# Attention and ternary FFN on 8 cores: quantizing on GpSimd alone, paced casts, packed side work

**Trace summary.** One profiled execution on the slowest core, in us unless ns is written; L12 is line 12 of the kernel. 1 busy time (PEld: TensorE's weight loads), 2 busy tenths in 40 slices (PEclk: granted clock), 3 DMA queues, 4 the chain that ended last, 5 costly groups with the idle time before them and its releaser, 6 DMA issues.

```text
span 1177.8 us, 14482 instructions; the slowest of 8 cores (1161.1 to 1177.8 us)
## 1 busy us (share of the span) xinstructions
PE 949.6 (81%) x4836; PEld 381.9 (32%) x4836; DVE 540.9 (46%) x688; ACT 615.7 (52%) x471; POOL 239.2 (20%) x277
## 2 busy tenths in 40 slices
PE   2384687975873999587899789899898999999990
PEld 1141233321321333232333233333333444444440
DVE  1041567564747773344645533134463425733125
ACT  0282587883772999465778667666666200012000
POOL 1010000754202002566500006000000510006004
PEclk9697699997986999798999889999999999999996
DMA  9929765678402661766501102321111262213211
GB/s 147 198 43 159 225 216 198 205 256 283 123 1 74 235 218 55 271 218 214 200 29 36 45 28 98 135 81 46 36 55 36 72 237 86 72 55 116 99 36 72
DMA packets 48935, 147.42 MB, mean 125 GB/s; under 512 B 6624, under 2 KB 6624, under 8 KB 46816
## 3 DMA queue, kind: packets, MB, share of 16 engines
q1 hardware_dynamic: 34128, 85.66, 22.6%
q0 software_dynamic: 14736, 60.83, 19.0%
HBM read 141.22 MB, written 18.87 MB: 136 GB/s over the span
## 4 chain that ended last, share of the span: by engine, by line
PE 53%; DMA 18%; DVE 12%; ACT 6%; issue 5%; POOL 4%; DVEq 0%; POOLq 0%; ACTq 0%; SPq 0%
PE gps L522 14%; PE gps L536 14%; DMA qld<-w2P 7%; PE pvO L602 5%; DMA qin<-w1P 5%; PE spsP L576 4%; PE pvD L608 4%; PE gps L494 3%; ACT Pst L673 3%; DMA wv_bf<-wvP 3%; PE gps L511 2%; PE spsP L584 2%; POOL qld L404 2%; DVE den_sb L694 2%; ACT Tst L658 2%
## 5 line engine op out<-in xcount | busy, mean ns | idle before, releaser
L658 ACT ACTIVATE Tst<-spsP 128x1024 f32<-128x1024 f32 x288 | 281.0, 1023 | 184.7 <-PE spsP L576 116.9
L673 ACT ACTIVATE Pst<-Tst,cm 128x3072 bf16<-128x3072 f32 x96 | 274.0, 2854 | 13.3 <-PE pvD L608 0.9
L522 PE MATMUL gps<-QT,ring 128*128 128x512 bf16 x1024 | 238.4, 390 | 33.8 <-DVE QT L754 25.1
L536 PE MATMUL gps<-hT,ring 128*128 128x512 bf16 x1024 | 234.3, 386 | 14.9 <-DVE hT L794 9.7
L522 PEld LDWEIGHTS gps<-QT,ring 128*128 128x128 fp8e4 x1024 | 98.7, 100 | 168.9 <-issue 64.3
L576 PE MATMUL spsP<-QT,KT 64*128 64x512 bf16 x576 | 105.8, 399 | 55.2 <-ACT Tst L658 51.7
L536 PEld LDWEIGHTS gps<-hT,ring 128*128 128x128 fp8e4 x1024 | 98.2, 99 | 146.2 <-issue 37.9
L602 PE MATMUL pvO<-Pst,Vv 128*64 128x512 bf16 x576 | 121.3, 413 | 22.9 <-DVE QT L696 22.7
L644 ACT ACTIVATE hT<-gps,b_sb 128x512 bf16<-128x512 f32 x67 | 45.8, 683 | 170.8 <-PE gps L522 170.6
L608 PE MATMUL pvD<-Pst,vrep 128*64 128x512 bf16 x576 | 119.7, 407 | 0.0
L794 DVE TENSOR_SCALAR hT<-gps,b_sb 128x512 bf16<-128x512 f32 x61 | 45.5, 746 | 154.4 <-PE gps L522 154.4
(11 more groups left out here) (72 smaller groups left out, 694.0 us busy)
## 6 DMA issues: line engine op xcount, KB each, us to landing
qin<-w1P SPq DMA_DIRECT2D x32, 512.0 KB, 7.4
qld<-w1P POOLq DMA_DIRECT2D x32, 512.0 KB, 5.4
qin<-w2P SPq DMA_DIRECT2D x32, 512.0 KB, 5.5
ring<-w1q SPq DMA_DIRECT2D x64, 256.0 KB, 2.6
qld<-w2P POOLq DMA_DIRECT2D x32, 512.0 KB, 5.4
ring<-w2q SPq DMA_DIRECT2D x64, 256.0 KB, 2.7
ring<-wob SPq DMA_DIRECT2D x32, 256.0 KB, 3.7
xb<-xP POOLq DMA_DIRECT2D x6, 1024.0 KB, 22.1
```

What stands on the lines that cost most here:

```text
L522: mm = tensor.matmul(out[:, :], weight(tile, (fc % 2) * 8 + dc), QT_r[:, k, dc, :], start=(dc == 0), stop=(dc == DCH - 1))
L536: mm = tensor.matmul(out[:, :], weight(tile, fc % 16), hT[:, fc * 512:(fc + 1) * 512], start=(fc == 0), stop=(fc == NFC - 1))
L658: scalar.activation(Tst[:, (T % 3) * 1024:(T % 3 + 1) * 1024], spsP[T % 2][:, :], AF.Tanh, scale=1.0 / 240.0).then_inc(sem["tanh"], 1)
L673: scalar.activation(Pst[c % 2][:, :], Tst[:, :], AF.Exp, bias=cm30[:, :], scale=30.0).then_inc(sem["expd"], 1)
```

**Old kernel.**

| | before |
|---|---|
| median time (3 runs) | 1181.52 us |
| profiled execution: time | 1179.37 us |
| profiled execution: span of the slowest core (core 7) | 1177.8 us |
| spans of all cores | 1161.1 to 1177.8 us |
| TensorE busy | 949.6 us (81%) |
| ScalarE busy | 615.7 us (52%) |
| VectorE busy | 540.9 us (46%) |
| GpSimd busy | 239.2 us (20%) |
| moved by DMA | 147.42 MB, mean 125 GB/s |

**Task.**

```python
def _layernorm(x, axis=-1, eps=1e-5):
    m = jnp.mean(x, axis=axis, keepdims=True)
    v = jnp.var(x, axis=axis, keepdims=True)
    return (x - m) / jnp.sqrt(v + eps)

# attention: 16 heads, 4 key/value heads, D = 64, window 1024, softcap 30
q = (x @ Wq.T); k = (x @ Wk.T); v = (x @ Wv.T)
scores = einsum('bqhd,bkhd->bhqk', q, k) * SCALE
scores = SOFTCAP * jnp.tanh(scores / SOFTCAP)
mask = (j <= i) & (j > i - WINDOW)
p = softmax(where(mask, scores, NEG)); attn = (p @ v) @ Wo.T
# FFN, with both weights made ternary
def _quantize(W):
    gamma = jnp.mean(jnp.abs(W))
    return jnp.clip(jnp.round(W / (gamma + EPS)), -1.0, 1.0)
h = relu(x @ _quantize(W1).T + b1)      # d_ff = 4096
ffn = h @ _quantize(W2).T + b2
# whole layer
x = _layernorm(x + attn(x))
x = _layernorm(x + ffn(x))              # x is (4, 4096, 1024) float32
```

**Patch.** GpSimd does the whole of the quantizing: clip to plus or minus the threshold, scale and round, take the rounding constant off, write BF16, and store with a cast to FP8. Its loads move to SyncE's queue. GpSimd also subtracts the mean in LayerNorm 1. The casting loads of the x blocks 4 and 5 and of Wo wait for progress of the W1 sums. The bias tables are loaded near the head of SyncE's queue, and only the relus wait for them. VectorE's side work is packed by cost, behind the evacuations of a slot; in slots with fewer than three fill items VectorE does every relu. FFN1's first group waits for LayerNorm 1 chunk by chunk.

```diff
@@ plan
-    spread(aux, 2, 2.5, [("gamma", i, 0) for i in range(32)])
-    aux[15].append(("thr", 0, 0))
-    spread(aux, 16, 2.2, [("quant", i, 0) for i in range(26)])
-    spread(aux, 33, 2, [("quant", i, 0) for i in range(26, 32)])
-    spread(aux, 19, 1.5, [("gamma", i, 0) for i in range(32, 41)])
-    spread(aux, 34, 2, [("gamma", i, 0) for i in range(41, NPASS)])
-    aux[46].append(("thr", 1, 0))
-    spread(aux, 46, 2.3, [("quant", i, 0) for i in range(32, NPASS)])
+COST = {"gamma": 1.25, "cast1": 0.95, "rstd1": 3.4, "norm1": 1.25}
+ROOM = (3.8, 3.8, 1.3)
+    def pack(first, tasks, share=1.0, over=0.0):
+        c = first
+        for task in tasks:
+            while used[c] + COST[task[0]] > share * ROOM[c % 3] + over and c < NSLOT - 1:
+                c += 1
+            aux[c].append(task)
+            used[c] += COST[task[0]]
...
+        pack(c, [("rstd1", k, 0)], 1.0, 3.5)
+        pack(c + 1, [("norm1", k, dc) for dc in range(DCH)], 1.0, 4.0)
...
+    pack(2, [("gamma", i, 0) for i in range(32)])
+    aux[16].append(("thr", 0, 0))
+    for n, i in enumerate(range(32, 46)):
+        pack(18 + n, [("gamma", i, 0)])
+    pack(33, [("gamma", i, 0) for i in range(46, NPASS)])
+    aux[43].append(("thr", 1, 0))
@@ group_table
-            order.append((item, "s" if item[0] == "f1" and pos in (0, 2) else "v"))
+            few = len(FILL[c]) < 3
+            order.append((item, "s" if item[0] == "f1" and pos in (0, 2) and not few else "v"))
@@ sync_order
+QUANT_AT = ([15 + n * 2 // 3 for n in range(32)] + [43 + n * 2 // 3 for n in range(32)])
+        loads.append((QUANT_AT[max(i - 3, 0)], "quant", i, 0))
@@ p_sync
+            def quant_load(i):
+                if i == 0:
+                    sync.wait_ge(sem["q1red"], 28)
+                if i >= 3:
+                    sync.wait_ge(sem["q2cmp"], i - 2)
+                src = w1P[i] if i < 32 else w2P[i - 32]
+                sync.dma_start(qld[i % 3][:, :], src).then_inc(sem[f"qld{i % 3}"], 16)
...
+            sync.dma_start(b1_sb[:, :], b1c).then_inc(sem["bl"], 16)
+            sync.dma_start(b2_sb[:, :], b2c).then_inc(sem["bl"], 16)
             sync.wait_ge(sem["gwk"], 16)
             sync.dma_start(vrep[:, :], validrep).then_inc(sem["vrl"], 16)
-            sync.wait_ge(sem["gwv"], 16)
-            sync.dma_start(b1_sb[:, :], b1c).then_inc(sem["bl"], 16)
-            sync.dma_start(b2_sb[:, :], b2c).then_inc(sem["bl"], 16)
@@ p_gpsimd
                 if cb == 4:
                     gpsimd.wait_ge(sem["g"], g_done(("k", 0, 1)))
+                    gpsimd.wait_ge(sem["q1red"], 6)
                 elif cb == 5:
                     gpsimd.wait_ge(sem["g"], g_done(("k", 1, 1)))
+                    gpsimd.wait_ge(sem["q1red"], 14)
...
             for hc in range(DCH):
+                gpsimd.wait_ge(sem["q1red"], 20 + hc)
                 gpsimd.dma_start(wob[hc], woP[hc]).then_inc(sem["wos"], 16)
...
-                gpsimd.tensor_scalar(qld[i % 3][:, :], qld[i % 3][:, :], inv[:, w:w + 1], ROUND,
-                                     ALU.mult, ALU.add).then_inc(sem["qm"], 1)
-                if i >= 1:
-                    gpsimd.wait_ge(sem["q2cmp"], i)
-                    quant_store(i - 1)
-                    if i + 2 < NPASS:
-                        quant_load(i + 2)
+                q = qld[i % 3][:, :]
+                chain(gpsimd.tensor_scalar(q, q, lim[:, w:w + 1], nlim[:, w:w + 1], ALU.min, ALU.max))
+                chain(gpsimd.tensor_scalar(q, q, inv[:, w:w + 1], ROUND, ALU.mult, ALU.add))
+                if i >= NQO:
+                    gpsimd.wait_ge(sem[f"qout{i % NQO}"], 16 * (i // NQO))
+                gpsimd.tensor_scalar(qout[i % NQO][:, :], q, -ROUND, 1.0, ALU.add, ALU.mult
+                                     ).then_inc(sem["q2cmp"], 1)
+                gpsimd.wait_ge(sem["q2cmp"], i + 1)
+                dst = (w1q if i < 32 else w2q)[(i % 32) // 2][:, (i % 2) * 1024:(i % 2 + 1) * 1024]
+                gpsimd.dma_start(dst, qout[i % NQO][:, :]).then_inc(sem[f"qout{i % NQO}"], 16)
...
+            def ln1_center(k):
+                gpsimd.wait_ge(sem["gd"], GROUP[("st1", k, 0)][2])
+                xk = x2[k % 2]
+                for dc in range(DCH):
+                    c = slice(dc * 512, (dc + 1) * 512)
+                    gpsimd.tensor_tensor(xk[:, c], xk[:, c], mean1[:, :], ALU.subtract
+                                         ).then_inc(sem["xc"], 1)
...
+            for i in range(NPASS):
+                quantize(i)
+                if i == 23:
+                    ln1_center(0)
+            ln1_center(1)
+            ln2_out(0)
+            ln1_center(2)
+            ln2_out(1)
+            ln1_center(3)
+            ln2_out(2)
+            ln2_out(3)
@@ p_tensor
-                if fc == 0:
-                    tensor.wait_ge(sem["x2b"], DCH * (k + 1))
                 for dc in range(DCH):
+                    if fc == 0:
+                        tensor.wait_ge(sem["x2b"], DCH * k + dc + 1)
@@ p_scalar
+                scalar.wait_ge(sem["bl"], 16 * 2)
                 scalar.wait_ge(sem["g"], n + 1)
...
-            scalar.wait_ge(sem["bl"], 16 * 2)
             for c in range(NSLOT):
@@ p_vector
-            def quantize(i):
-                vector.wait_ge(sem["qm"], i + 1)
-                if i >= 2:
-                    vector.wait_ge(sem[f"qout{i % 2}"], 16 * (i // 2))
-                vector.tensor_scalar(qout[i % 2][:, :], qint[i % 3], 1.0, -1.0, ALU.min, ALU.max,
-                                     saturate=False).then_inc(sem["q2cmp"], 1)
...
-                chain(vector.tensor_tensor(xk[:, c], xk[:, c], mean1[:, :], ALU.subtract))
+                vector.wait_ge(sem["xc"], DCH * k + dc + 1)
                 chain(vector.tensor_tensor(xk[:, c], xk[:, c], rstd1[:, :], ALU.mult))
                 vector.tensor_copy(QT_r[:, k, dc, :], xk[:, c]).then_inc(sem["x2b"], 1)
...
-                if c % 3 and tasks and evac and tasks[0][0] in ("gamma", "quant"):
-                    side_work(tasks.pop(0))
-                for n, it in enumerate(evac):
-                    evacuate(it)
-                    if n == 0 and len(evac) == 2 and tasks and tasks[0][0] in ("gamma", "quant"):
-                        side_work(tasks.pop(0))
+                for it in FILL[c][:2]:
+                    if GROUP[it][1] == "v":
+                        evacuate(it)
+                first = 1 if c % 3 == 2 and AUX[c] and AUX[c][0][0] == "gamma" else 0
+                for task in AUX[c][:first]:
+                    side_work(task)
                 if c % 3 == 2 and c < NCHUNK:
                     normalize(c // 3)
```

More of the change, by code:

```diff
@@ L11 @@
 FP8 = mybir.dt.float8e4
-I16 = mybir.dt.int16
 AF = mybir.ActivationFunctionType
@@ L39 @@
 NPASS = 64
+NQO = 2
 def spread(slots, first, per, items):
@@ L86, in plan @@
     spread(fill, 0, 2, [k_item(2, 0)] + v_items(1) + v_items(2))
-    spread(fill, 3, 1.67,
+    spread(fill, 3, 1.63,
            [k_item(0, 1), k_item(1, 1), k_item(2, 1)] + q_items(2, 1)
-           + [k_item(3, 0)] + v_items(3) + q_items(3, 0) + [k_item(3, 1)] + q_items(3, 1)
+           + [k_item(3, 0)] + v_items(3) + q_items(3, 0) + [k_item(3, 1)]
            + [k_item(4, 0)] + v_items(4) + q_items(4, 0) + [k_item(4, 1)]
[L91 to L95, removed]
+           + [k_item(5, 0)] + v_items(5) + q_items(5, 0) + [k_item(5, 1)] + q_items(3, 1))
+    fill[16].append(("gam", 0, 0))
+    spread(fill, 25, 2, wo_items(0) + q_items(4, 1)[:2] + [("st1", 0, 0), ("st1", 0, 1)]
+           + q_items(4, 1)[2:] + q_items(5, 1))
     spread(fill, 34, 2, f1_items(0))
-    fill[46].append(("gam", 1, 0))
+    fill[43].append(("gam", 1, 0))
     first = f2_items(0, 0, 1)
@@ L115, in plan @@
     aux = [[] for _ in range(NSLOT)]
-    spread(aux, 2, 2.5, [("gamma", i, 0) for i in range(32)])
-    aux[15].append(("thr", 0, 0))
-    spread(aux, 16, 2.2, [("quant", i, 0) for i in range(26)])
-    spread(aux, 33, 2, [("quant", i, 0) for i in range(26, 32)])
-    spread(aux, 19, 1.5, [("gamma", i, 0) for i in range(32, 41)])
-    spread(aux, 34, 2, [("gamma", i, 0) for i in range(41, NPASS)])
-    aux[46].append(("thr", 1, 0))
-    spread(aux, 46, 2.3, [("quant", i, 0) for i in range(32, NPASS)])
+    used = [0.0] * NSLOT
+    def pack(first, tasks, share=1.0, over=0.0):
[5 more added lines that the diff above has]
+            used[c] += COST[task[0]]
     sqrt_at = {}
     for k in range(NBLK):
-        spread(aux, where[("wo", k, DCH - 1)], 4, [("cast1", k, dc) for dc in range(DCH)])
-        c = where[("st1", k, 1)] + (1 if k < 3 else 0)
+        c = where[("wo", k, DCH - 1)]
+        pack(c, [("cast1", k, dc) for dc in range(DCH)], 1.0, 5.0)
+        c = where[("st1", k, 1)] + 1
         sqrt_at[c] = SQRT_OF[("st1", k)]
-        spread(aux, c + 1, 4, [("norm1", k, dc) for dc in range(DCH)])
+        pack(c, [("rstd1", k, 0)], 1.0, 3.5)
+        pack(c + 1, [("norm1", k, dc) for dc in range(DCH)], 1.0, 4.0)
```

(69 more changed lines are left out.)

6 lines of the change are left out of this document (removed), and 2 rows, old and new, of the table SEMS.

**Outcome.** Change in run time: -6.1%.

| | before | after |
|---|---|---|
| undisturbed runs | 1181.0, 1181.5, 1183.2 us | 1106.9, 1112.6 us |
| ratio to before, 95% interval | | 0.939, 0.9328 to 0.9451 |
| profiled execution: time | 1179.37 us | 1112.63 us |
| its span, slowest core | 1177.8 us (core 7) | 1111.1 us (core 0) |
| TensorE busy | 949.6 us | 929.0 us |

The kernel is faster by 6.1%. The plain median of the four runs after is 1137.33 us, because in two of them the cores of one die ran at a lower clock (0.88 to 0.90 against 0.94); they are left out of the ratio. TensorE's busy time after is not less work: that trace lacks 90 of the 4836 matmul records, and core 7, which has them all, was busy for 934.1 us.

What follows compares the result with a forecast made beforehand. The prediction took TensorE to be held up by suppliers in the first half, less so later. Gains 12 + 6 + 8 + 10 + 5 + 20 = 61, less 6, gave 55 us off: 1127 us, range 1098 to 1160.

Steps and rivals of the forecast that it cites:

- Bias tables: Start of the kernel: tables go first and only the relu waits for them; 12 of the 17.93 us taken off.
- Casting loads behind the W1 pass: W1 pass, whose loads stand on the chain for 26.70 us: casts put behind the pass take off 6 us.
- W1 quantizing: 245 to 282 us, TensorE idle 19.65 us: GpSimd quantizing alone replaces the two-engine hand-over; 8 us off.
- its rival: SyncE's queue: quantizing loads wait for GpSimd, blocking loads behind; at 6 us a piece about 1195 us; slower 0.05.
- LayerNorm 1 of block 0: 350 to 380 us: subtraction leaves VectorE, FFN1 starts on its first chunk; 10 of 19.12 us idle off.
- ScalarE's relus: 380 to 466 us, ScalarE busy 80.70 of 86 us: it loses its relus; 5 us off.
- W2 quantizing: 466 to 600 us: no hand-over, start three slots sooner, done ahead of FFN2 of block 0; 20 of 29.29 us off.
- Given back: No one place named: transfers that now collide earlier cost 6 us of the summed gain.

**Why the prediction was right, and which terms were not.**

ScalarE runs one exp for each of the 96 chunks of the attention; their starts, exp 0 to exp 95, are the ruler by which stretches of the two kernels are compared here.

**The main cause.** The time falls by 6.1%, some 72 us, in three parts. The bias tables first are worth about 18 us: with them late again the changed kernel took 1130.9 us (ratio to before 0.9542 against 0.939). A W1 pass that no longer stops TensorE is worth about 25 us: with the pacing of the casting loads, the order on VectorE (sums ahead of and between evacuations), the pace of the sums and the plan of the early projections (a part of the change that its printed diff leaves out) all as before, the changed kernel took 0.9604 of the time before. That leaves about 3.96% - 1.5% = 2.5%, 29 us, for the rest, above all quantizing on GpSimd alone: in that last kernel exp 48 to 60, the stretch of W2 quantizing, took 90.3 us against 115.1 before. The 29 us is a difference of runs, which takes the parts as simply adding up; of the rest only one piece was run by itself, when the kernel before with just the clip moved to GpSimd took 1170.5 us (0.9886, about 13 us less). Each of the three is known to about 8 us.

**Bias tables: 12 us forecast, 17.4 at the first exp, 18 in the total.** The mechanism was right and the size too small: 12 of the 17.93 us of transfer were taken, without a reason for the rest. At 33.74 us, when the scores were ready, nothing else was missing. With the tables late again the delay was 18.9 us at exp 0, 18.1 at exp 24 and 22.2 at exp 95, so the head start stays whole.

**Casting loads behind the W1 pass: 6 us forecast.** This term was mis-sized most. From exp 0 to exp 24 the kernel gained 35.5 - 5.6 = 29.9 us. The forecast saw one load of 26.70 us on the chain and took a part of it. It missed how the loss comes about: VectorE works in order, so while it waits for a late piece to sum (10.4 us the longest) the evacuations behind the sum wait too, then TensorE for a PSUM bank, then ScalarE, which waited 30.4 us for scores between 76 and 150 us. Four parts of the change act on this one loss and share it. Undone one at a time they cost little: order 0 us, pace of the sums 5 us (0.9433), pacing of the casts 9 us (0.9466); the plan was not tried alone. Undone on top of each other they cost, by the ratios, 9 us (pacing), 17 (and order), 18 (and the sums' pace) and 25 (and the plan); at exp 24, one trace each, 13.1, 7.4, 18.9 and 31.1. That the second is below the first shows how coarse these steps are: the sum of the four is shown, the share of each is not. The forecast also missed the price: a paced cast brings x block 5 later, and chunks 12 to 18 took 9.3 us on average, against 6.3 without pacing.

**W1 quantizing: 8 us forecast, about -4.5 measured** (exp 24 to 30, 57.8 us before, 62.3 after). This step failed. The forecast put the loss down to the hand-over between GpSimd and VectorE alone and took nothing off for the loads, which moved to SyncE's queue. The hand-over did cost: with just the clip moved to GpSimd, and the loads still issued by GpSimd, the kernel before took 48.3 us here, 9.5 less, and TensorE waited 8.3 us for the first weight tile of Wo, not 13.4 (the next six chunks gave 6.8 us of it back). But the kernel after and eight variants of it, all with the loads in SyncE's queue, took 58.9 to 62.6 us, and TensorE waited 14.1 us for that tile in the kernel after. SyncE's queue, from which the tile is loaded, spends 38.9 us of 205 to 262 us waiting for GpSimd to free a quantizing buffer. That is the mechanism that the prediction named as its rival, at a small scale; no run moved the loads back alone, so the queue as the cause is a reading. A piece takes 5.04 us on average, not the 6 us that the rival supposed. The forecast's own rows give 3 x 1.12 + 0.84 = 4.20 us, not 4.3, and its 145 us for 32 pieces are 4.5 each; measured are about 161. Left out were 0.17 and 0.22 us between the passes and 0.52 us ahead of the store.

**LayerNorm 1 of block 0: 10 us forecast, 7.9 measured.** Right in size as far as one trace tells (63.4 to 71.1 us in kernels with the same code here, 73.2 before), for a mixed reason. Eight subtractions of 0.68 us left VectorE, but its eight casts behind them, 0.52 us each on average before, took 1.32 us while GpSimd quantized beside them, which gives 6 us back. The rest I read, without a run of its own, as FFN1 starting on the first chunk and two clips that are no longer in between.

**ScalarE's relus: 5 us forecast, 3.7 measured.** A chunk of FFN1 fell from 6.6 to 6.3 us, close to ScalarE's own three tanh and one exp, 3 x 1.02 + 2.85 = 5.9 us. With just the clip moved to GpSimd it stayed at 6.6 us, so quantizing is not the cause; the relus were not tried alone.

**W2 quantizing: 20 us forecast, 22.1 measured** (exp 48 to 60). The size was right, but only one of the two reasons given is borne out. The hand-over is: in the kernel before with the clip alone moved, chunks 48 to 51 fell from 12.1 to 6.5 us. The start three slots sooner is not: with the threshold three slots later the changed kernel took 90.2 us for this stretch, against 93.0. What the later start costs comes behind it: chunks 66 to 72 took 60.7 us against 54.5, as VectorE waited 8.8 us for the subtraction of block 1 and its first multiply then took 9.01 us; in total 1117.2 us (0.9454), which is not clear of noise. FFN2's tiles did come late with the clip alone moved (27.3 us of waits), but the changed kernel with the same late threshold waited 5.6 us; a piece took 5.67 us in the one and 4.97 in the other.

**Given back: 6 us forecast for colliding transfers, 9.8 measured** after exp 60. No cause is shown. The eight subtractions of block 1 held up one cast of VectorE for 8.73 us, with the attention's division behind it, for which TensorE then waited 6.8 us, and chunks 66 to 69 grew from 18.8 to 27.3 us together. But chunks 69 to 72 fell from 34.9 to 27.2 us, so the six took 54.5 us against 53.6: the blocked cast hardly counts in the sum. The 5.5 us behind exp 95 lie mostly within what kernels with the same code differ by there (266.2 to 270.7 us, 271.0 in the kernel after, 265.5 before).

The forecast summed to 55 us; by the traces it is 66.7 us between the spans of the two slowest cores, and by the timed runs 72. The terms that came out larger (23.9, 5.4 and 2.1 us) outweighed those that came out smaller (12.5, 3.8, 2.1 and 1.3). So the kernel came out faster for reasons that the prediction named in the main, but that the total lies so near is partly luck: misses of 31 us one way and 20 us the other cancelled.

**What to carry to other kernels.**

When an in-order engine serves both a stream of slow loads and evacuations that another engine waits for, count every late load as a stop of the whole pipeline. Order, pacing and pace of the side work may all treat that one loss, so undo them together before calling any of them useless. A wait at the head of this program cost its full length in the end, so let each engine wait for a small table only where it uses it. Work that is moved to an idle engine needs three checks: whether its own rate (here 5.04 us a piece) still finishes ahead of the consumer, whether it blocks the engine it was meant to relieve, and what stands behind its loads in the queue that now issues them. And a stretch that grew proves no loss until the next one is read as well: what chunks 66 to 69 lost, chunks 69 to 72 gave back.

**What the runs showed of the hardware.**

A run of GpSimd instructions that do not wait for each other can block an instruction of VectorE until the whole run is over. GpSimd's eight subtractions took 9.84 us, and a float32 to bf16 cast that started 1.4 us into them took 8.73 us; in seven of the eight other kernels with these subtractions the longest of the same casts took 7.7 to 9.2 us, at a median of 0.43 us. In the eighth, the one with W2's threshold three slots later, it was a multiply of two SBUF tensors that took 9.01 us instead of 0.68. The Trainium skill, page "SBUF — State Buffer", section "SBUF: two separate sides", says that VectorE in a two-port mode, or with two SBUF inputs against a GpSimd instruction that reads SBUF, and GpSimd hold their shared port pair exclusively for a whole instruction, and that the other fully blocks. This case agrees on the blocking and shows more: it lasted over the ends of several instructions, until the last was through.

Where GpSimd waits between its passes (0.17 to 0.22 us), VectorE seems to get in: beside the quantizing the casts took 1.08 to 1.73 us, and each ended some 0.3 us after the pass that it had met. The timeline of VectorE in LayerNorm 1 of block 0, kernel after:

```profile
307.04 1.16 DVE L786 CAST QT<-x2a 128x512 bf16<-128x512 f32 x1
308.12 0.67 DVE L785 TENSOR_TENSOR x2a<-x2a,rstd 128x512 f32<-128x512 f32 x1
308.89 1.08 DVE L786 CAST QT<-x2a 128x512 bf16<-128x512 f32 x1
309.90 0.67 DVE L785 TENSOR_TENSOR x2a<-x2a,rstd 128x512 f32<-128x512 f32 x1
310.67 1.66 DVE L786 CAST QT<-x2a 128x512 bf16<-128x512 f32 x1
```

The multiply by rstd (0.67 us) is not slowed here. It is GpSimd that is: a pass that starts 0.02 us after a multiply takes 1.56 us instead of 1.05.

```profile
308.14 1.56 POOL L431 TENSOR_SCALAR qout<-qld 128x1024 bf16<-128x1024 f32 x1 [0.22 <-POOL qld L428]
```

All of this is a reading of start times and durations; no run took GpSimd's work away from beside these instructions.
